# A transformer block on one core: output product from split operands, half a round later

## The edit

The output product of tiles 0 to 6 is computed from `wo_hi`, `wo_lo`, `a_hi` and `a_lo` in three products; tile 7 keeps the single one. ScalarE writes `a_hi` beside `attnT`, GpSimd computes `a_lo`. On TensorE the attention transposes move behind the key projection, the product into the next round's first half, the branch transposes to its second half. VectorE's gate and addition are placed accordingly. ScalarE copies the raw h of tiles 3 to 7 (before: 3 to 5) and GpSimd scales them. In round 1 the keys are masked ahead of the exponentials and two of eight transfers of the third keys are issued by ScalarE; the conditions are taken later and the output bias is computed earlier, in another bank.

```diff
--- before.py
+++ after.py
@@ -91,8 +91,9 @@
         hid = sb("hid", [P, FC, T])
 
         h_hi, h_lo = ([sb(f"{n}{i}", [D, T], F32R) for i in range(2)] for n in ("h_hi", "h_lo"))
-        wk_hi, wk_lo, wq_hi, wq_lo, wv_hi, wv_lo = (sb(n, [P, D], F32R) for n in (
-            "wk_hi", "wk_lo", "wq_hi", "wq_lo", "wv_hi", "wv_lo"))
+        wk_hi, wk_lo, wq_hi, wq_lo, wv_hi, wv_lo, wo_hi, wo_lo = (sb(n, [P, D], F32R) for n in (
+            "wk_hi", "wk_lo", "wq_hi", "wq_lo", "wv_hi", "wv_lo", "wo_hi", "wo_lo"))
+        a_hi, a_lo = (sb(n, [P, T], F32R) for n in ("a_hi", "a_lo"))
         w1_hi, w1_lo = (sb(n, [P, FF], F32R) for n in ("w1_hi", "w1_lo"))
         w2_hi, w2_lo = (sb(n, [P, FC * D], F32R) for n in ("w2_hi", "w2_lo"))
         hid_hi, hid_lo = (sb(n, [P, FC, T], F32R) for n in ("hid_hi", "hid_lo"))
@@ -133,8 +134,8 @@
         (s_ps, max_ready, dif_ready, prob_ready, probT_ps, probT_ready, o_ps, rsum_ready, attn_ready) = map(sem, (
             "s_ps", "max_ready", "dif_ready", "prob_ready", "probT_ps", "probT_ready", "o_ps", "rsum_ready",
             "attn_ready"))
-        (attnT_ps, attnT_ready, wo_ps, z_ready, zT_ps, x2_ready) = map(sem, (
-            "attnT_ps", "attnT_ready", "wo_ps", "z_ready", "zT_ps", "x2_ready"))
+        (attnT_ps, attnT_ready, alo_ready, wo_ps, z_ready, zT_ps, x2_ready) = map(sem, (
+            "attnT_ps", "attnT_ready", "alo_ready", "wo_ps", "z_ready", "zT_ps", "x2_ready"))
         (ff_ps, hid_hi_ready, hid_ready, w2_ps, z2_ready, z2T_ps, y_ready, y_out) = map(sem, (
             "ff_ps", "hid_hi_ready", "hid_ready", "w2_ps", "z2_ready", "z2T_ps", "y_ready", "y_out"))
 
@@ -168,9 +169,9 @@
             return (t // 2 + 1) * 16 * V_DMAS
 
         UNITS = 2 * NS
-        COPIED = (3, 4, 5)
+        COPIED = range(3, NS)
         K0_DVE = 3
-        KEYS_SP = 5
+        KEYS_SP = (0, 5, 6)
 
         def store_half(eng, i):
             c = (FIRST, SECOND)[i]
@@ -219,7 +220,7 @@
                 else:
                     sp.wait_ge(kexp_zero, 5)
                 sp.wait_ge(k_ready, t)
-                for e in range(KEYS_SP if t == 1 else KB):
+                for e in range(KEYS_SP[t] if t < 3 else KB):
                     spread_keys(sp, p, e)
 
             def expand_v(t):
@@ -356,7 +357,15 @@
             rstd_units(3)
             less_mean(3)
 
+            def low_of_attn(t):
+                pool.wait_ge(attnT_ready, t + 1)
+                if t:
+                    pool.wait_ge(wo_ps, t)
+                pool.tensor_tensor(a_lo[:, :], attnT[:, :], a_hi[:, :], ALU.subtract).then_inc(alo_ready, 1)
+
             def attend(t):
+                if t > 1:
+                    low_of_attn(t - 2)
                 shift(t + 2)
                 if t == 0:
                     times_rstd(3)
@@ -364,6 +373,9 @@
                 if t > 0:
                     rstd_units(t + 3)
                     normalize(t + 3)
+                if t == 1:
+                    pool.wait_ge(wo_in, 16)
+                    split_weights(3, wo_lo, wo_sb, wo_hi)
                 if t == NS - 1:
                     rstd_units(NS + 3)
                 if t == 6:
@@ -376,6 +388,7 @@
 
             def feed(t):
                 if t == 0:
+                    low_of_attn(NS - 2)
                     normalize(NS + 3)
                 elif t > 1 and t + 11 < UNITS:
                     if t + 11 > UNITS - 3:
@@ -486,14 +499,22 @@
                 if t:
                     pe.wait_ge(x2_ready, t)
                 else:
-                    pe.wait_ge(obias_ready, 1)
+                    pe.wait_ge(ada_ready, 2)
                 for j in range(SB):
                     last = nc.tensor.transpose(ps_b[:, j * P:(j + 1) * P], attn[t % 2][:, j, :], ident[:, :])
                 last.then_inc(attnT_ps, 1)
 
             def out_project(t):
                 pe.wait_ge(attnT_ready, t + 1)
-                nc.tensor.matmul(ps_b[:, :], wo_sb[:, :], attnT[:, :], start=True, stop=True).then_inc(wo_ps, 1)
+                if t == NS - 1:
+                    nc.tensor.matmul(ps_b[:, :], wo_sb[:, :], attnT[:, :], start=True, stop=True).then_inc(wo_ps, 1)
+                    return
+                if t == 0:
+                    pe.wait_ge(wlo_ready, 4)
+                nc.tensor.matmul(ps_b[:, :], wo_lo[:, :], a_hi[:, :], start=True, stop=False)
+                nc.tensor.matmul(ps_b[:, :], wo_hi[:, :], a_hi[:, :], start=False, stop=False)
+                pe.wait_ge(alo_ready, t + 1)
+                nc.tensor.matmul(ps_b[:, :], wo_hi[:, :], a_lo[:, :], start=False, stop=True).then_inc(wo_ps, 1)
 
             def branch_transposes(t):
                 pe.wait_ge(z_ready, t + 1)
@@ -600,25 +621,23 @@
             for r in (GATE1, SHIFT2, SCALE2, GATE2):
                 last = condition(r, ps_b[:, (r - GATE1) * B:(r - GATE1 + 1) * B])
             last.then_inc(ada_ps, 1)
+            pe.wait_ge(wo_in, 16)
+            pe.wait_ge(vx_ready, 2)
+            nc.tensor.matmul(ps_k[:, 0:1], wo_sb[:, :], biasT[:, V_B:V_B + 1],
+                             start=True, stop=True).then_inc(obias_ps, 1)
             scores(2)
             values(0)
-
-            def out_bias():
-                pe.wait_ge(wo_in, 16)
-                pe.wait_ge(ada_ready, 2)
-                nc.tensor.matmul(ps_b[:, 0:1], wo_sb[:, :], biasT[:, V_B:V_B + 1],
-                                 start=True, stop=True).then_inc(obias_ps, 1)
 
             def attend(t):
                 n = 2 * t
                 prob_transposes(n - 1, 0)
-                if t > 1:
-                    branch_transposes(t - 2)
                 xn_transposes(t + 2)
                 prob_transposes(n - 1, 1)
                 if t == 1:
+                    pe.wait_ge(obias_ready, 1)
                     project_k(2)
-                    out_bias()
+                else:
+                    out_project(t - 2)
                 if t + 1 < NS:
                     project_q(t + 1)
                 else:
@@ -629,7 +648,8 @@
                 scores(n + 1)
 
                 prob_transposes(n, 0)
-                attn_transposes(t - 1)
+                if t > 1:
+                    branch_transposes(t - 2)
                 if t + 1 < NS:
                     project_v(t + 1)
                 prob_transposes(n, 1)
@@ -638,7 +658,7 @@
                 if t + 1 == NS:
                     pe.wait_ge(vx_ready, NS)
                     up(0, 1)
-                out_project(t - 1)
+                attn_transposes(t - 1)
                 values(n)
                 if t + 1 < NS:
                     scores(n + 2)
@@ -647,12 +667,13 @@
                 attend(t)
 
             prob_transposes(PAIRS - 1, 0)
-            branch_transposes(NS - 2)
             pe.wait_ge(dif_ready, PAIRS)
             up(0, 2)
             prob_transposes(PAIRS - 1, 1)
+            out_project(NS - 2)
             up(0, 3)
             xn_transposes(NS + 2)
+            branch_transposes(NS - 2)
             pe.wait_ge(probT_ready, 2 * PAIRS)
             down(0, 0)
             values(PAIRS - 1)
@@ -768,6 +789,8 @@
                 act.wait_ge(attnT_ps, t + 1)
                 if t:
                     act.wait_ge(wo_ps, t)
+                if t < NS - 1:
+                    nc.scalar.activation(a_hi[:, :], ps_b[:, :], ACT.Copy)
                 nc.scalar.activation(attnT[:, :], ps_b[:, :], ACT.Copy).then_inc(attnT_ready, 1)
 
             def high_of_h(u):
@@ -820,7 +843,7 @@
             exps(0)
             act.wait_ge(kexp_zero, 5)
             act.wait_ge(k_ready, 1)
-            for e in range(KEYS_SP, KB):
+            for e in range(KEYS_SP[1], KB):
                 spread_keys(act, 1, e)
             take_probT(0, 0)
             act.wait_ge(q_ps, 1)
@@ -832,22 +855,26 @@
             def attend(t):
                 n = 2 * t
                 take_probT(n - 1, 0)
-                if t == 1:
-                    take_conditions()
                 take_probT(n - 1, 1)
                 if t + 2 in COPIED:
                     copy_h(t + 2)
-                exps(n)
                 if t == 1:
                     mask_k(2)
+                exps(n)
                 if t + 1 < NS:
                     take_q(t + 1)
                 high_of_h(t + 2)
+                if t == 1:
+                    act.wait_ge(k_ready, 2)
+                    for e in range(KEYS_SP[2], KB):
+                        spread_keys(act, 0, e)
 
                 take_probT(n, 0)
-                take_attnT(t - 1)
+                if t == 1:
+                    take_conditions()
                 take_probT(n, 1)
                 exps(n + 1)
+                take_attnT(t - 1)
                 if t + 2 < NS:
                     mask_k(t + 2)
                 if t == 5:
@@ -1062,31 +1089,28 @@
             v_blocks(1)
             stats_in(4)
             finish_stats(4)
-
-            def out_bias():
-                dve.wait_ge(biasT_ready, 2)
-                dve.wait_ge(obias_ps, 1)
```

(19 more changed lines are left out.)

## The computation

```python
ada = (c @ W_ada + b_ada)[:, None, :]
shift1, scale1, gate1, shift2, scale2, gate2 = jnp.split(ada, 6, axis=-1)
h = _layernorm(x) * (1.0 + scale1) + shift1
Q, K, V = h @ Wq + bq, h @ Wk + bk, h @ Wv + bv      # each (B, N, 16, 8)
scores = jnp.einsum('bqhd,bkhd->bhqk', Q, K) / np.sqrt(HEAD_DIM)
attn_out = jnp.einsum('bhqk,bkhd->bqhd', softmax(scores), V).reshape(B, N, D_MODEL)
x = x + gate1 * (attn_out @ Wo + bo)
h = _layernorm(x) * (1.0 + scale2) + shift2
return x + gate2 * (gelu(h @ W1 + b1) @ W2 + b2)
```

## Baseline

| what | value |
|---|---|
| time, median of 3 runs | 170.46 us (170.15 to 172.23) |
| profiled execution | 169.36 us, of which the span is 167.4 us |
| TensorE matmuls (PE) busy | 155.6 us, 93% |
| VectorE (DVE) busy | 139.6 us, 83% |
| ScalarE (ACT) busy | 115.6 us, 69% |
| GpSimd (POOL) busy | 100.4 us, 60% |
| TensorE between 45 and 90 us | 45.0 of 45 us busy |
| VectorE between 60 and 90 us | 28.6 of 30 us busy |
| TensorE on the chain that ended last | 73% |

### Its profile

How to read it: one execution, slowest core, us unless ns; L and a number is a source line. 1 busy time by engine, 2 the same in 40 slices (tenths; PEclk the granted TensorE clock), 3 DMA queues, 4 the chain that set the end, 5 groups by cost and what they waited for, 6 DMA issues and landing times.

```text
span 167.4 us, 5414 instructions
## 1 busy us (share of the span) xinstructions
PE 155.6 (93%) x2135; PEld 117.4 (70%) x2135; DVE 139.6 (83%) x314; ACT 115.6 (69%) x188; POOL 100.4 (60%) x104
## 2 busy tenths in 40 slices
PE   5977879996999999999999999999999999999991
PEld 4743458675778777868767777778688778868870
DVE  4998997295799799999899999898898996939674
ACT  2888585864784783776686726986869778868960
POOL 8599992590482590570842874969725798963200
PEclk9999999999999999999999999999999999999999
DMA  4940551174554644565336230000020201202203
GB/s 129 291 131 2 118 116 36 19 107 125 92 117 92 94 103 83 80 141 88 61 73 95 35 74 4 2 4 2 0 63 4 63 25 37 63 0 67 63 24 101
DMA packets 13542, 11.82 MB, mean 71 GB/s; under 512 B 1855, under 2 KB 11342, under 8 KB 13518
## 3 DMA queue, kind: packets, MB, share of 16 engines
q1 hardware_dynamic: 12286, 10.50, 29.0%
q10 hardware_dynamic: 1232, 0.98, 2.1%
HBM read 3.35 MB, written 2.10 MB: 33 GB/s over the span
## 4 chain that ended last, share of the span: by engine, by line
PE 73%; POOL 11%; DVE 6%; issue 3%; ACT 2%; DMA 2%
PE ps_o L478 15%; PE ps_p L464 11%; PE ps_s L454 10%; PE ps_b L496 4%; PE ps_x L402 3%; POOL rstd L273 3%; PE ps_q L409 3%; PE ps_q L412 3%; PE ps_q L410 2%; POOL h_lo L321 2%; POOL xn L305 2%; PE ps_b L502 2%; POOL xn L299 2%; PE ps_k L412 2%; PE ps_b L491 2%
## 5 line engine op out<-in xcount | busy, mean ns | idle before, releaser
L765 ACT ACTIVATE probT<-ps_p 128x512 f32<-128x512 f32 x32 | 19.1, 598 | 23.5 <-PE ps_p L464 23.4
L317 POOL TENSOR_TENSOR hT<-hT,adaT 128x512 f32<-128x512 f32 x15 | 17.4, 1159 | 25.7 <-DVE hT L901 25.4
L966 DVE TENSOR_TENSOR hid_lo<-hid,hid_hi 128x512 fp32r<-128x512 f32 x32 | 25.4, 802 | 7.4 <-ACT hid L791 7.3
L478 PEld LDWEIGHTS ps_o<-vexp,probT 128*32 128x32 f32 x1024 | 23.3, 110 | 9.0 <-issue 6.5
L478 PE MATMUL ps_o<-vexp,probT 128*32 128x36 f32 x1024 | 25.2, 199 | 0.0
L321 POOL TENSOR_TENSOR h_lo<-hT,h_hi 128x512 fp32r<-128x512 f32 x14 | 18.2, 1302 | 10.7 <-ACT h_hi L779 10.7
L917 DVE TENSOR_REDUCE smax<-ps_s 128x32 f32<-128x1024 f32 x16 | 19.6, 1222 | 4.3 <-PE ps_s L454 4.2
L454 PE MATMUL ps_s<-kexp,qT 64*32 64x256 f32 x512 | 18.1, 382 | 3.6 <-issue 2.0
L464 PE MATMUL ps_p<-ident,prob 128*128 128x128 f32 x128 | 20.3, 281 | 1.1 <-ACT probT L765 1.0
L464 PEld LDWEIGHTS ps_p<-ident,prob 128*128 128x128 f32 x128 | 14.0, 140 | 9.6 <-issue 8.0
L924 DVE TENSOR_TENSOR sdif<-ps_s,smax 128x1024 f32<-128x1024 f32 x16 | 19.6, 1222 | 0.5
(11 more groups left out here) (169 smaller groups left out, 362.9 us busy)
## 6 DMA issues: line engine op xcount, KB each, us to landing
kexp<-kTm SPq DMA_DIRECT2D x53, 64.0 KB, 2.4
vexp<-vx SPq DMA_DIRECT2D x32, 72.0 KB, 2.4
x_sb<-in_x_dram SPq DMA_DIRECT2D x7, 256.0 KB, 4.2
out_dram<-x_sb SPq DMA_DIRECT2D x7, 256.0 KB, 2.3
w_sb<-in_L_cond_W_dram SPq DMA_DIRECT2D x2, 256.0 KB, 3.3
x_sb<-in_x_dram SPq DMA_DIRECT2D x2, 128.0 KB, 2.9
wada_sb<-in_L_cond_W_ada_dram ACTq DMA_DIRECT2D x1, 256.0 KB, 4.3
kexp<-kTm ACTq DMA_DIRECT2D x3, 64.0 KB, 2.6
```

The source lines that it names most:

```text
L317: pool.tensor_tensor(h, h, ada(SHIFT2 if u >= NS else SHIFT1, u % NS), ALU.add).then_inc(h_ready, 1)
L478: last = nc.tensor.matmul(ps_o[b * N:(b + 1) * N, o:o + Q4 * VW], probT[n % 2][:, j, g * P + b * N:g * P + (b + 1) * N], vexp[p][:, :, ((n ...
L765: nc.scalar.activation(probT[n % 2][:, j, :], ps_p[:, :], ACT.Copy).then_inc(probT_ready, 1)
L966: nc.vector.tensor_tensor(hid_lo[:, c, :], hid[:, c, :], hid_hi[:, c, :], ALU.subtract).then_inc(hid_lo_ready, 1)
```

## A guess before measuring

TensorE was taken to bound the kernel, gapless from about 40 us, so only its work and new waits count. Terms -1.0 - 1.3 + 2.0 + 3.0 gave +2.7 us, to 173.0 us, range 170.2 to 175.2.

## On the chip

Slower: a run takes 3.5% more time than it did.

The changed kernel takes 176.62 us (median of 4 runs, 176.34 to 177.46) against 170.35 us for the kernel before. The ratio is 1.035, 95% interval 1.027 to 1.043: slower. No engine's work explains the loss: TensorE is busy 155.5 us (155.6 before), VectorE 137.8 us (139.6), ScalarE 120.2 us (115.6), GpSimd 112.1 us (100.4). The ratios in this document leave out runs in the chip's slower state, and each is taken against runs of the kernel before that were made beside it (median 171.37 us for the first four experiments, 170.41 for the last two).

What follows compares the result with a forecast made beforehand.

Steps and rivals of the forecast that it cites:

- the sum: Whole kernel: savings of 1.0 and 1.3 us against added waits of 2.0 and 3.0 us, net +2.7 us.
- round 7's two waits: TensorE in round 7: 0.33 us for the emptied bank and about 0.5 us for VectorE's addition, as in other rounds.
- Cheaper output product: Output product on TensorE's chain: three split products take 0.72 us instead of 0.86, saving 1.0 us over seven.
- The third keys: Before the fifth scores: keys come about 2 us earlier, cutting TensorE's 1.49 us wait; 1.3 us gained.
- Wait for the emptied bank: Between halves of the first probability transposes: four transposes fill 0.44 of 0.77 us; 0.33 us waited, 2.0 in six rounds.
- Wait for VectorE's addition: Attention transposes after the key projection wait for the earlier branch's addition: about 0.5 us in six rounds, 3.0 in all.
- GpSimd's subtraction fits ahead of the product: Low part of the attention on GpSimd: claimed ready before TensorE's output product, so no cost was counted.

Runs made afterwards that it cites:

- the first four experiments: Changed kernel with attention transposes in the x-transposes' bank (174.03 us), output product between probability transposes (174.40), split undone (177.23), or both moves plus ScalarE reordered (172.79).
- the last two: Changed kernel with attention transposes in another bank, output product between probability transposes, end stage reordered: 170.74 us; kernel before with only the third-keys part: 168.86 us.

## Review

### Why the prediction was right in its direction and wrong in its time

The main cause: the new order makes TensorE, which was busy without a gap in rounds 2 to 6, wait in every one of them. Those rounds took 56.93 us before and 62.25 us after, and 5.02 us of the latter are waits. With the split undone and the new order kept, the same rounds still had 5.02 us of waits. With the attention transposes put into another bank and the output product placed between the probability transposes, and nothing of the split removed, they took 56.97 us (in a kernel that differs otherwise only in the end stage); with ScalarE's copies of the feed-forward weights moved as well, 55.99. A second part, 3.5 us, arises in the end stage, which is round 7 and the start of the feed-forward part: 24.00 us before, 27.47 after, and 27.31 with the new order without the split.

- **Net time.** The forecast was +2.7 us, to 173.0 us, with a range of 170.2 to 175.2 and a chance of 0.30 for over 2% slower; measured were 176.62 us, 6.3 us more than before. The sign was right, the size less than half. Three steps failed: the end stage, for which the sum had no cost beyond round 7's two waits; the waits of the sixth round, which were taken to be as long as the others; and the slower transposes after each wait, which were put at nothing. The forecast's terms come to 3.45 us for rounds 2 to 6 and about 0.6 for the end stage; measured were 5.32 and 3.47.
- **Cheaper output product, 0.14 us each: right.** Three split products took 0.70 us against 0.86. With the split undone and the order kept, the kernel took 177.23 us, and rounds 2 to 6 were 0.8 us longer, 0.16 for each of their five products.
- **One product left round 1: not in the sum.** The product of tile 0 moved from round 1 to round 2, and so one more stands in the end stage. That gave almost nothing in round 1, where TensorE still waited 0.57 us for the third keys: 13.88 us in the profiled execution, against 13.99 with the keys' part of the change alone and the product in its old place. In the end stage a product costs 0.70 us.
- **The third keys, 1.3 us gained: right, a little small.** The kernel before with only this part (keys masked ahead of the exponentials in round 1, two of the eight transfers issued by ScalarE) took 168.86 us, 1.6 us less than the kernel before beside it. It hides some of the loss of the rest.
- **Wait for the emptied bank, 0.33 us a round: right.** It measured 0.34 us in rounds 2 to 5 and 0.58 in round 6, where ScalarE was still copying weights. With the product placed in that gap the kernel took 174.40 us and the waits were gone from those rounds.
- **Wait for VectorE's addition, 0.5 us in six rounds: right in its mechanism, too small in sum.** It measured 0.48 us in a normal round. In round 6 it was 1.2 us: that round has no key projection, so TensorE reaches the transposes 0.7 us sooner, and VectorE's chain from the scores to the addition does not get shorter. In round 7 it was 0.6 us. The sum is 3.7 us where 3.0 was forecast, and the transposes after such a wait took 0.63 us instead of 0.44, about 1.1 us more in six rounds. After the wait for the emptied bank they took 0.63 instead of 0.53, about 0.6 us more in six rounds. No term of the sum held these. With the attention transposes in a bank of their own the kernel took 174.03 us.
- **"GpSimd's subtraction fits ahead of the product": right for the rounds of the changed kernel.** In the kernels with both repairs it no longer fitted in round 7, where TensorE waited 0.7 and 1.2 us for it.
- **The end stage: missing.** The sum took no cost there beyond round 7's two waits. It grew by 3.47 us, of which 2.46 are waits and 1.01 busy time of TensorE. ScalarE has to copy the attention transposes at the end of round 7, twice with the split, and only then loads its table and runs the first gelu; TensorE waited 1.53 us for a copy of probabilities behind it. Without the split this wait was 1.0 us, but the stage as a whole hardly shorter (27.31 us). Putting the last two copies of probabilities ahead of the gelu did not bring the time back: with both repairs and this order the end stage still took 27.32 us, and the kernel 170.74 us. In its profile, against that of the kernel before, round 1 is 1.57 us shorter, rounds 2 to 6 are level and the end stage is 3.32 us longer, which makes 1.8 us of span; the medians are only 0.3 us apart, largely because the profiled execution of the kernel before was 1.0 us below its median.
- **The slower start.** The profiled execution shows the third scores 0.86 us late, waiting for the second keys. That this is the change's is not shown. In six kernels with the changed kernel's instructions up to there the scores start between 23.79 and 25.30 us, in the two with the old ones at 23.79 and 24.11, and the same five key transfers on the first queue take 3.1 to 4.4 us to issue.

The Trainium skill, "TensorE: Matmul & The Clock Gate", Part 2, phase ⑤, says that a matmul's drain overlaps the next one's fill (its last results leave while the next one's data enter). The longer first transposes after a wait, 0.63 against 0.44 us, agree with that: after a wait there is nothing to overlap with.

Open: what holds the end stage at 27.3 us once the two places in the rounds are repaired. Its waits are then for GpSimd's low part of the attention (0.7 us) and for the feed-forward's low and high parts (0.8 and 0.5 us). A kernel with the repairs and without the split was not run.

### What to carry to other kernels

When one engine is busy without a gap, a reordering costs nothing in work and can still cost per cent: for each place that is moved, name what it now has to wait for, subtract the work that stands between, and do so for the odd rounds as well, where a piece of that work is missing. Moving work of the busy engine into the time in which another engine empties a shared bank took away one wait here, and another bank the other. A change of several parts should be timed in parts: here the keys' part alone was 1.6 us faster, inside a change that was 6.3 us slower.

### What the runs showed of the hardware that was not expected

TensorE's clock fell after one long wait. In the kernel with both repairs in the rounds and ScalarE's copies of the feed-forward weights moved, TensorE did almost nothing for 2.9 us, and the granted clock of the next 4.2 us averages 0.59, near the lower of its two levels (half, 1.2 of 2.4 GHz), before it is full again (columns as above: busy us of PE first, granted clock third from the end):

```profile
110.50:113.40 2.90, 0.10 (x1) 0.00 (x0) 1.40 (x3) 2.89 (x6) 0.27 (x1) 1.00 0.00 0
113.40:117.60 4.20, 4.18 (x71) 3.40 (x71) 3.17 (x12) 2.04 (x4) 2.21 (x2) 0.59 0.02 4
117.60:120.00 2.40, 2.40 (x15) 2.00 (x13) 2.25 (x4) 0.26 (x1) 2.32 (x3) 1.00 0.01 3
```

The 64 value products took 2.23 us there, 1.57 us elsewhere:

```profile
115.44 2.23 PE L493 MATMUL ps_o<-vexp,probT 128*32 128x36 f32 x64
```

In the changed kernel the wait of 1.53 us left the clock at 1.00:

```profile
114.00:116.00 2.00, 0.55 (x3) 0.10 (x1) 0.62 (x2) 1.92 (x4) 1.92 (x3) 1.00 0.00 0
116.00:120.00 4.00, 3.92 (x38) 3.24 (x40) 3.17 (x6) 3.26 (x6) 1.10 (x2) 1.00 0.01 4
```

The same page of the Trainium skill, Part 1, has the default state throttled and activity releasing it, and names these two levels; the drop after idleness agrees.

The other surprise is how unevenly the same transfers are issued: five key transfers took 3.10 us in the profiled execution of the kernel before (timeline, the queue of SP)

```profile
18.89 3.10 SPq L184 DMA_DIRECT2D kexp<-kTm  x5
```

and 4.00 us in that of the changed kernel, whose instructions up to there are the same.

```profile
18.83 4.00 SPq L185 DMA_DIRECT2D kexp<-kTm  x5
```
